# Single q and k buffers in the first stage, and QKV matmuls that wait for the transposed activations instead of the rope tables

## The diff under test

In the main loop of the first stage, q and k each have one buffer instead of two, and their copies wait for the readers of the tile before (t-1) instead of two tiles before. The scratch tile of the square in the layer norm is a tile of its own instead of one shared with the gate's exponential. The QKV matmuls at the start of each attention layer wait for the AQ load and the transposed activations, and no longer for the rope load and the multiplies on the rope tables. The transposes after the rotation still wait for those.

```diff
--- before.py
+++ after.py
@@ -194,20 +194,15 @@
         bg_r = self.sb(stA, "bg_r", [1, D])
         carry = [self.sb(stA, "carryA", [1, 1024]), self.sb(stA, "carryB", [1, 1024])]
         cU = self.sb(stA, "k_cU", [128, 128])
-        scrA = [self.sb(stA, f"scrA{i}", [128, 1024]) for i in range(3)]
-        qb2 = self.sb(stA, "qb2", [128, 1024])
-        kb2 = self.sb(stA, "kb2", [128, 1024])
+        scrA = [self.sb(stA, f"scrA{i}", [128, 1024]) for i in range(5)]
         g2f = self.sb(stA, "g2f", [128, 1024], F32)
         pP1 = self.ps(stA, "pP1", [128, 1024])
         pP2 = self.ps(stA, "pP2", [128, 1024])
         pP3 = self.ps(stA, "pP3", [128, 1024])
         pRow = self.ps(stA, "pRow", [1, 1024])
 
-        (q_sb0, k_sb0, kv_sb, t1_sb) = self.scr
-        (tan_sb, ao_sb, s_sb) = scrA
-        sq_sb = tan_sb
-        qsb = [q_sb0, qb2]
-        ksb = [k_sb0, kb2]
+        (q_sb, k_sb, kv_sb, t1_sb) = self.scr
+        (tan_sb, g2_sb, ao_sb, s_sb, sq_sb) = scrA
         stat = self.stat
 
         for dst, src in ((self.cI, self.dI), (cU, self.dU), (self.cMA, self.dMA),
@@ -338,14 +333,14 @@
               wait=w, inc=[("pe", 1)])
             pe_K = C["pe"]
             w = [("pe", pe_Q)]
-            if t > 1:
-                w.append(("ve", ve_t1[t - 2]))
-            E("se", lambda e, t=t: e.copy(qsb[t % 2][:], pP1[:]), wait=w)
+            if t > 0:
+                w.append(("ve", ve_t1[t - 1]))
+            E("se", lambda e: e.copy(q_sb[:], pP1[:]), wait=w)
             se_q[t] = C["se"]
             w = [("pe", pe_K)]
-            if t > 1:
-                w.append(("ve", ve_kv[t - 2]))
-            E("se", lambda e, t=t: e.copy(ksb[t % 2][:], pP2[:]), wait=w)
+            if t > 0:
+                w.append(("ve", ve_kv[t - 1]))
+            E("se", lambda e: e.copy(k_sb[:], pP2[:]), wait=w)
             se_k[t] = C["se"]
             if t >= 3:
                 w = [("ve", ve_ext[t - 3])]
@@ -359,8 +354,7 @@
             w = [("pe", pe_V), ("se", se_k[t])]
             if t > 0:
                 w.append(("pe", pe_T[t - 1]))
-            E("ve", lambda e, t=t: e.tensor_tensor(kv_sb[:], pP3[:], ksb[t % 2][:],
-                                                   op=OP.mult),
+            E("ve", lambda e: e.tensor_tensor(kv_sb[:], pP3[:], k_sb[:], op=OP.mult),
               wait=w)
             ve_kv[t] = C["ve"]
             w = [("se", se_k[t]), ("ve", ve_kv[t])]
@@ -390,8 +384,7 @@
                                                    carry[t % 2][:], op=OP.add),
               wait=[("pe", pe_T[t])])
             ve_car[t] = ("ve", C["ve"])
-            E("ve", lambda e, t=t: e.tensor_tensor(t1_sb[:], pP2[:], qsb[t % 2][:],
-                                                   op=OP.mult),
+            E("ve", lambda e: e.tensor_tensor(t1_sb[:], pP2[:], q_sb[:], op=OP.mult),
               wait=[("pe", pe_C[t]), ("se", se_q[t])])
             ve_t1[t] = C["ve"]
             if t > 1:
@@ -523,7 +516,7 @@
 
         def emit_mm(t):
             pq = pQKV[t % 2]
-            w = [dq_done, ("ve", ve_qs2), db_rope]
+            w = [dq_done, ("ve", self.xt_ready)]
             if t > 1:
                 w.append(("ve", ve_roped_by_t[t - 2]))
 
```

## The program it belongs to

```python
# first stage: gated cumulative attention
q, k, v = split(x @ W_qkv.T + b_qkv, 3)
g = sigmoid(x @ W_gate.T + b_gate)
x = layernorm(x + q * cumsum(k * v, axis=1) * g)
x1 = x
# then two layers (l = 0, 1)
h = shift_token(x)                       # second half of the width comes from the token before
q, k, v = split(h @ wqkv[l], 3)          # 8 heads of 64
q = rotary(l2norm(q) * q_scale[l]); k = rotary(l2norm(k) * k_scale[l])
x = x + local_attention(q, k, v) @ wo[l] # windows of 512, softmax
h = layernorm(shift_token(x)) * ln_g[l] + ln_b[l]
a, gg = split(h @ w1[l] + b1[l], 2)
x = x + (a * gelu(gg)) @ w2[l] + b2[l]
out = layernorm(x1 + x)
```

## Where the time went without the edit

| what | value |
|---|---|
| time, two runs | 3585.17 and 3692.09 us (median 3638.63) |
| time of the profiled execution | 3594.43 us |
| span of its slowest core (core 7) | 3592.9 us |
| TensorE matmuls busy | 2624.4 us (73%) |
| VectorE busy | 1536.8 us (43%) |
| ScalarE busy | 581.1 us (16%) |
| GpSimd busy | 516.7 us (14%) |
| mean granted TensorE clock and span, core 7 | 0.733, 3592.9 us |
| mean granted TensorE clock and span, core 2 | 0.743, 3549.8 us |

### One profiled run, no edit

One profiled execution on the slowest core, in us unless ns is written; L12 is line 12 of the kernel. 1 busy time (PEld: TensorE's weight loads), 2 busy tenths in 40 slices (PEclk: granted clock), 3 DMA queues, 4 the chain that ended last, 5 costly groups with the idle time before them and its releaser, 6 DMA issues.

```text
span 3592.9 us, 34475 instructions; the slowest of 8 cores (3549.8 to 3592.9 us)
## 1 busy us (share of the span) xinstructions
PE 2624.4 (73%) x10044; PEld 954.8 (27%) x10044; DVE 1536.8 (43%) x2354; ACT 581.1 (16%) x958; POOL 516.7 (14%) x933
## 2 busy tenths in 40 slices
PE   3636885666888875599999666688887459999960
PEld 2212332221222221134334322122222114333420
DVE  4873664565444444321331256544444332222116
ACT  0101111111222311111011011122231210100101
POOL 3000001000000003133333100000000313523300
PEclk9766998775555556699999877555555669988975
DMA  5022002000000006375565200000000736736512
GB/s 80 0 30 41 15 15 57 2 1 0 1 1 1 1 12 93 51 92 78 78 95 79 44 4 0 1 1 1 1 1 12 104 46 85 101 59 92 79 47 94
DMA packets 136867, 143.09 MB, mean 40 GB/s; under 512 B 33436, under 2 KB 115356, under 8 KB 136688
## 3 DMA queue, kind: packets, MB, share of 16 engines
q0 software_dynamic: 129632, 128.01, 24.8%
q1 hardware_dynamic: 7056, 12.88, 1.0%
HBM read 249.90 MB, written 12.58 MB: 73 GB/s over the span
## 4 chain that ended last, share of the span: by engine, by line
PE 52%; DVE 23%; issue 8%; DMA 7%; ACT 5%; POOL 3%; DVEq 1%; ACTq 0%; SPq 0%; POOLq 0%
PE pA L1103 7%; PE pG L1108 6%; PE pP L297 5%; PE pX3a L1159 5%; PE pX3b L1159 5%; PE pAV L731 4%; DMA W1g<-w_i 3%; DVE g2f L318 3%; DVE scr L686 3%; DVE XT L165 2%; PE pST L781 2%; PE pST L778 2%; PE pS L673 1%; PE pS L781 1%; PE pS L778 1%
## 5 line engine op out<-in xcount | busy, mean ns | idle before, releaser
L1103 PE MATMUL pA<-HN,W1a 128*128 128x512 bf16 (+1 forms) x1408 | 360.0, 402 | 76.5 <-DMA W1g<-w_i 47.8
L1127 DVE SCALAR_TENSOR_TENSOR HG<-pA,b1ac,scr 128x512 bf16<-128x512 f32 (+1 forms) x176 | 132.1, 750 | 572.3 <-ACT scr L1122 572.3
L1108 PE MATMUL pG<-HN,W1g 128*128 128x512 bf16 (+1 forms) x1408 | 349.3, 393 | 0.0
L1085 POOL DMA_DIRECT2D W1a<-w_i x352 | 213.5, 606 | 725.9 <-PE pG L1108 721.4
L1122 ACT ACTIVATE scr<-pG,b1gc 128x512 bf16<-128x512 f32 (+1 forms) x176 | 121.1, 688 | 856.7 <-PE pG L1108 856.7
L534 PE MATMUL pQKV<-AQ,XT 128*128 128x512 bf16 x768 | 226.5, 466 | 8.6 <-DVE rope L508 8.6
L1089 POOL DMA_DIRECT2D W1g<-w_i x352 | 216.6, 615 | 20.0 <-issue 20.0
L801 DVE TENSOR_TENSOR APT<-APT,m 128x128 bf16<-128x128 bf16 x256 | 57.6, 225 | 371.5 <-ACT APT L797 371.5
L1103 PEld LDWEIGHTS pA<-HN,W1a 128*128 128x128 bf16 (+1 forms) x1408 | 141.0, 102 | 267.6 <-issue 141.4
L831 POOL DMA_DIRECT2D AO<-wo_i x8 | 4.3, 561 | 1396.4 <-DVE AoT L764 1396.4
L1108 PEld LDWEIGHTS pG<-HN,W1g 128*128 128x128 bf16 (+1 forms) x1408 | 142.4, 101 | 181.1 <-issue 46.3
(11 more groups left out here) (227 smaller groups left out, 3346.0 us busy)
## 6 DMA issues: line engine op xcount, KB each, us to landing
W1a<-w_i POOLq DMA_DIRECT2D x320, 128.0 KB, 6.1
W1g<-w_i POOLq DMA_DIRECT2D x320, 128.0 KB, 6.4
W2i<-w_i POOLq DMA_DIRECT2D x42, 256.0 KB, 26.9
wst<-Wqkv POOLq DMA_DIRECT2D x24, 256.0 KB, 4.1
AQ<-wqkv_i POOLq DMA_DIRECT2D x16, 384.0 KB, 13.9
XS<-x POOLq DMA_DIRECT2D x16, 256.0 KB, 15.8
x1h<-XS SPq DMA_DIRECT2D x16, 256.0 KB, 2.1
out<-of_sb SPq DMA_DIRECT2D x8, 512.0 KB, 3.1
```

Source lines behind the costliest of these rows:

```text
L1085: E("ge", lambda e, j=j, b5=b5, wa=wa, l=l, bb=bb: e.dma_start(out=W1a[bb][:, 512 * j:512 * j + wa], in_=self.dw1[l, 128 * j:128 * (j + 1) ...
L1103: ins = e.matmul(pA[pp][0:wh, :], W1a[bb][:, 512 * j + 128 * i5:512 * j + 128 * i5 + wh], HNc[:, 512 * j:512 * (j + 1)], start=(j == 0), s ...
L1108: ins = e.matmul(pG[pp][0:wh, :], W1g[bb][:, 512 * j + 128 * i5:512 * j + 128 * i5 + wh], HNc[:, 512 * j:512 * (j + 1)], start=(j == 0), s ...
L1127: E("ve", lambda e, wh=wh, pc=pcglob, pp=pp: e.scalar_tensor_tensor(HG[0:wh, 512 * pc:512 * (pc + 1)], pA[pp][0:wh, :], b1ac[0:wh, pc:pc + ...
```

## Forecast, written ahead of the run

TensorE was taken to set the first stage's 17.1 us period and VectorE to lead the rest of each attention layer. 0 - 8.6 us from 3585.17 and 3594.43 gave about 3577 to 3586; forecast 3580 us, range 3555 to 3640.

## Measured

Change in run time: -0.46%.

The changed kernel took a ratio of 0.9954 of the time before, 95% interval 0.9938 to 0.9970: 0.46% less. On the 3567 us or so at which most executions of the kernel before run that is about 16 us, with 11 to 22 us inside the interval. (The plain medians, 3586.77 us before over 42 runs and 3557.19 us after over 43, contain runs in which the cores of one die ran at a lower granted clock; the ratio leaves those out.) The lowest times of the two are 3552.92 and 3543.19 us, 9.7 us apart.

What follows compares the result with a forecast made beforehand.

Steps and rivals of the forecast that it cites:

- The buffers of the first stage: First stage: going back to single q and k buffers adds no new wait for TensorE, 0 us.
- The QKV matmuls were forecast to start 4.3 us earlier: Start of each attention layer: QKV no longer waits 4.30 us for the rope multiplies, beginning at about 634.3 instead of 638.63.
- VectorE was forecast to fit its multiplies in its idle time: Before the first Av copy: VectorE idled 7.47 us, so its 3.08 us of multiplies still fit in front.
- The rest of the layer follows whole: Attention layer after the first Av copy: led by VectorE, it moves whole with that copy, from 645.85 to about 641.6.
- The sum: Whole kernel: 0 us from the first stage minus 8.6 us of waits in both layers, 0.24% of the span.
- The rival: Whole program: the shift redistributes the granted clock, ending at about 3625 us although the wait is gone; no separate chance given.

## Looking back

### Why the prediction was right, and where it was too small

**The main cause.** The kernel is faster because the QKV matmuls of both attention layers no longer wait for the four VectorE multiplies on the rope tables. That wait was 4.30 us per layer, 8.6 us in all, and is gone. The timed ratio of the full change is 0.9954 (0.9938 to 0.9970). The ratios of its halves are wide: 0.9973 (0.9940 to 1.0005) with this wait alone changed, 1.0011 (0.9985 to 1.0037) with only the first-stage edits. A finer measure tells them apart: the median span of the four cores of a die, over all executions, of dies whose cores all had a mean granted clock of 0.739 or more. Against 3546.8 us before, it is 11.2 us less with the wait alone (interval 4 to 13), 2.1 us more with the first-stage edits alone (0 to 5), and 13.2 us less with both (10 to 15). With four more such multiplies put in front of the QKV matmuls of the kernel before, 6.4 us of work over both layers, it is 6.9 us more (3 to 13).

**The buffers of the first stage were forecast to be worth 0 us: right.** The argument was that the copy of q stands on ScalarE behind the Exp of the previous tile, which ends later than the product that the copy must now wait for. In the changed kernel the copy starts at 488.45 us, right behind the Exp at 488.16, while the product began at 479.88 us. The period stayed at 17.10 us. The Trainium skill, page "PSUM — Partial Sum Buffer", section "Engine vs sequencer instructions", calls the queues of ScalarE, VectorE and GpSimd strictly first in, first out; the trace agrees: the last matmuls of that Q began at 481.34 us and took 1.90, the product had ended at 481.11, and the copy still waited for the Exp, 5.2 us longer. The code says more than the times do. In front of the copy ScalarE has the square of the previous tile, and that waits for a VectorE sum which stands behind the product on VectorE. So the product is done before the copy's turn comes, whatever the durations, and the same holds for k. The second buffers could never be used for overlap, since the order of instructions had already taken it away.

**The QKV matmuls were forecast to start 4.3 us earlier: right.** Nothing else took the place of the removed wait. The loads of the weights AQ are issued ahead of that of the scale row which TensorE does wait for (606.0 to 609.6 us against 610.6 in the kernel before, core 7), and in the changed kernel QKV follows the scale matmul with no gap. Over the eight cores the time from the first scale matmul to the first QKV matmul fell from a median of 6.5 to 2.1 us in each layer.

**VectorE was forecast to fit its multiplies in its idle time: right, with 2.8 us to spare.** It idled 2.83 us before the first Av copy in the changed kernel. With four more multiplies (3.2 us) added there, the copy came 0.4 us later in the first layer and not later in the second (medians over the cores); with the same four added to the kernel before, the QKV matmuls came 3.2 us later.

**"The rest of the layer follows whole": right.** From the first Av copy to the last copy of transposed K it took 210.5 us before and 209.9 after in the first layer, 209.5 and 209.2 in the second. Nothing is given back. The 0.9 us in all that come on top are of the size by which these stretches differ between kernels that are alike in this stage: with the first-stage edits alone the first layer took 210.1 us.

**The time, 3580 us in a range of 3555 to 3640, was met in part by luck.** The sum was taken off two times, 3585.17 and 3594.43 us, and both lie above the 3567 us or so at which most executions of the kernel before run. The profiled one had lost time to the clock: cores 4 and 5 were at 0.74 and 0.76 for a part of the first stage and took 384.0 and 394.8 us for it, where the median over the cores is 353.8. The measured median of 3557.19 us lies 2 us inside the lower end of the range, and the median of those executions of the changed kernel that the ratio uses, about 3553 us, lies below it. Most of the 23 us between forecast and median is this starting level and not the effect. The range was widened upwards for clock losses, while the starting level already held some.

**The rival, that the granted clock is shared out anew and the program ends at about 3625 us, did not come.** With every execution counted, the median fell from 3586.77 to 3557.19 us.

**The sum, 8.6 us or 0.24%, is smaller than what was measured.** The ratio of 0.9954 is 0.46%, and its interval begins at 0.30%. By the dies the gain is 13.2 us, and its interval of 10 to 15 us leaves out 8.6 too. The lowest times, 9.7 us apart, are near the sum. So by the dies 2 to 7 us are missing from the sum, and no run shows which step they belong to. The sum took the stages behind the layer start as unchanged. In the two profiles the stretches from the first to the last W1 matmul of the feed-forward part do differ, by 10.4 and 4.3 us (medians of the cores) at the same instructions. But in the profile of before, part of that is the clock, with 0.81 on one core where the changed kernel has 1.00, and other profiles of kernels that still have the wait do not repeat it.

**What stays open.** Whether the missing microseconds belong to the change is not shown. The feed-forward stretches were 472.6 and 472.0 us in the changed kernel and 471.9 and 472.1 us with the wait alone, against 475.1 and 474.9 us with the first-stage edits alone and 473.1 and 474.4 us with four multiplies added to the kernel before. That leans a little toward an effect of the earlier start, 1 to 3 us per layer, which would be about what is missing. But the changed kernel with four more multiplies had 487.2 us in its first layer, so one execution scatters by more than the difference. The wait alone decides nothing either: its 4 to 13 us hold the 8.6 us of the sum and most of the 10 to 15 us of the full change.

### What to carry to other kernels

A wait list should name what the instruction reads and nothing more: a matmul that waited for a semaphore value from a later, unrelated VectorE step lost that step's whole length at the start of each layer, since its own inputs were long ready. A second buffer brings nothing where the instruction that fills it stands in program order behind the work it was to overlap with; look at what runs on the filling engine just before it, and at what that has itself waited for. For edits worth a few microseconds in 3567, judge first by the stage they act in: over eight cores the time from the scale matmul to QKV was 6.5 to 6.9 us before and 2.1 to 2.5 after, while the executions of the kernel before that the ratio uses, in one series, lie between 3557 and 3598 us. Where only whole times are at hand, the median core of each die over some ten executions told 7 us from nothing, where the time of the slowest core did not. And before a time is forecast as a sum from a starting level, see whether that level is one the kernel usually has.

### What was not expected of the hardware

Cores of one die can be granted different clocks in the same stretch of one execution: in the kernel before, core 7 had 0.81 and core 5 had 1.00 between 3170 and 3250 us of their spans (each counted from the core's own start), and between 400 and 480 us it was the other way round, core 5 at 0.76 and core 7 at 1.00. The main loop of the first stage, from the second k*v product to the last, then took 282.5 us on core 5 and 243.5 us on core 7.

```profile
core 5: us, PE busy (x) PEld busy (x) DVE busy (x) ACT busy (x) POOL busy (x), PEclk, DMA share, GB/s
400.00:480.00 80.00, 72.75 (x251) 23.87 (x249) 38.76 (x52) 13.95 (x20) 0.00 (x0) 0.76 0.04 14
...
core 7: us, PE busy (x) PEld busy (x) DVE busy (x) ACT busy (x) POOL busy (x), PEclk, DMA share, GB/s
400.00:480.00 80.00, 72.84 (x326) 26.99 (x326) 51.35 (x68) 15.63 (x24) 0.00 (x0) 1.00 0.04 14
```
